# Keys and values made in each attention layer's opening instead of in a block of their own

## What was changed

The block `context` is gone. Each attention layer loads the context and its own wk and wv, splits them, makes keys and values in its opening, stores them in DRAM and reads them back. The first layer takes keys between the transposes of x, and values between the scores of tile 0. The second layer loads and splits wk, wv and the context during the last chunks of the MLP's last tile, makes keys and values before the first transposes of x, and splits wo before them. The first x tile comes in four loads. The fills of the spare rows and of the order list move to the end of the first opening's transfers.

```diff
...
-def context(nc, ctx_t, wk, wv, bk, bv, k_out, v_out, order, spare_rows):
...
-def attention(core, layer, x_in, x_out, wq, wo, bq, k_dram, v_dram, row_dram):
+def attention(core, layer, x_in, x_out, ctx_t, wq, wk, wv, wo, bq, bk, bv, k_dram, v_dram, row_dram, fills):
...
-    OPENING = [(XT, i) for i in range(4)] + [(QT, i) for i in range(4)] + [(XT, i) for i in range(4)]
+    KEYS_4, VALUES_2, XT_0_4, QT_4, XT_4 = (
+        [(kind, i) for i in range(n)] for kind, n in ((KEY, 4), (VALUE, 2), (XT_0, 4), (QT, 4), (XT, 4)))
+    OPENING = KEYS_4 + VALUES_2 + XT_0_4 + QT_4 + XT_4 if final else XT_0_4 + KEYS_4 + QT_4 + XT_4 + VALUES_2
+    BANK_0 = 2
+    KEYS_DONE, VALUES_DONE, FIRST_DONE, QUERY_DONE, SECOND_DONE = (
+        OPENING.index(use) + 1 for use in ((KEY, 3), (VALUE, 1), (XT_0, 3), (QT, 3), (XT, 3)))
+    PAIRS_4 = [score_bank[k // 2][:, k % 2 * TILE:(k % 2 + 1) * TILE] for k in range(KC)]
     N_OPEN, N_STEP = len(OPENING), len(FULL_STEP)
...
+    def store_keys(sp):
+        sp.wait_ge(free, KEYS_DONE)
+        sp.dma_start(k_dram.rearrange("p h g n -> p (h g n)"),
+                     k_all[:].bitcast(F32).rearrange("p h g n -> p (h g n)")).then_inc(kv_stored, 16)
+
+    def store_values(sp):
+        sp.wait_ge(free, VALUES_DONE)
+        for b in range(2):
+            sp.dma_start(v_dram[b].rearrange("p h n -> p (h n)"),
+                         v_all[:, b].bitcast(F32).rearrange("p h n -> p (h n)")).then_inc(kv_stored, 16)
+
     def sync(sp, mlp):
+        def load_weight(raw, w, done):
+            sp.dma_start(raw[:], w.rearrange("(k p) n -> p k n", p=P)).then_inc(done, 16)
+
+        def load_keys_weight():
+            for h in range(2):
+                sp.dma_start(wk_raw[:, 2 * h:2 * h + 2], wk[2 * P * h:2 * P * (h + 1), :].rearrange(
+                    "(k p) n -> p k n", p=P)).then_inc(k_in[h], 16)
+
+        def load_context():
+            sp.dma_start(c_raw[:], ctx_t.rearrange("(k p) n -> p k n", p=P)).then_inc(c_in, 16)
+
+        def load_biases():
+            sp.dma_start(bias_k[:, :], bk).then_inc(small_in, 16)
+            sp.dma_start(bias_q[:, :], bq).then_inc(small_in, 16)
+            sp.dma_start(bias_v[:, :], bv.to_broadcast([P, D])).then_inc(small_in, 16)
+
+        def load_first_x():
+            for i in range(SUB):
+                sp.dma_start(x[:, 0, i], xv[0][:, i]).then_inc(x_first[i], 16)
+
         if final:
+            sp.wait_ge(mlp.piece_done, mlp.ALL_PIECES - CH + 3)
+            load_keys_weight()
+            load_weight(wv_raw, wv, v_in)
+            load_biases()
             sp.wait_ge(mlp.w_ready, mlp.ALL_CHUNKS)
-            sp.dma_start(raw[:, 0], wq.rearrange("(k p) n -> p k n", p=P)).then_inc(w_in[0], 16)
-            sp.dma_start(raw[:, 1], wo.rearrange("(k p) n -> p k n", p=P)).then_inc(w_in[1], 16)
-            sp.dma_start(bias_q[:, :], bq).then_inc(small_in, 16)
+            load_weight(wq_raw, wq, w_in[0])
+            load_weight(wo_raw, wo, w_in[1])
+            sp.wait_ge(mlp.piece_done, mlp.ALL_PIECES - CH + 11)
+            load_context()
             sp.wait_ge(mlp.scattered_out, mlp.ALL_SCATTERED)
-            sp.dma_start(x[:, 0], xv[0]).then_inc(x_loaded[0], 16)
+            load_first_x()
             sp.dma_start(x[:, 1], xv[1]).then_inc(x_loaded[1], 16)
-            sp.wait_ge(cleared, 2)
-            load_k(sp, 0)
-            load_v(sp, 0)
         else:
-            sp.dma_start(x[:, 0], xv[0]).then_inc(x_loaded[0], 16)
-            sp.dma_start(raw[:, 0], wq.rearrange("(k p) n -> p k n", p=P)).then_inc(w_in[0], 16)
+            load_first_x()
+            load_context()
+            load_keys_weight()
+            load_weight(wq_raw, wq, w_in[0])
+            load_biases()
+            sp.dma_start(core.gate_in[:, :], core.gates.to_broadcast([P, 4])).then_inc(small_in, 16)
             sp.dma_start(x[:, 1], xv[1]).then_inc(x_loaded[1], 16)
-            sp.dma_start(core.gate_in[:, :], core.gates.to_broadcast([P, 4])).then_inc(small_in, 16)
-            sp.dma_start(bias_q[:, :], bq).then_inc(small_in, 16)
-            sp.dma_start(raw[:, 1], wo.rearrange("(k p) n -> p k n", p=P)).then_inc(w_in[1], 16)
-            sp.wait_ge(cleared, 2)
-            load_k(sp, 0)
-            load_v(sp, 0)
-        for t in range(2):
-            sp.dma_start(res[:, t], xv[t]).then_inc(res_loaded[t], 16)
+            load_weight(wv_raw, wv, v_in)
+            sp.wait_ge(k_ready, KC)
+            load_weight(wo_raw, wo, w_in[1])
+        store_keys(sp)
+        sp.wait_ge(kv_stored, 16)
+        sp.wait_ge(cleared, 2)
+        load_k(sp, 0)
+        sp.dma_start(res[:, 0], xv[0]).then_inc(res_loaded[0], 16)
+        sp.wait_ge(w_ready, 1)
+        sp.dma_start(res[:, 1], xv[1]).then_inc(res_loaded[1], 16)
+        store_values(sp)
+        sp.wait_ge(kv_stored, 48)
+        load_v(sp, 0)
         if final:
             sp.wait_ge(w_ready, 2)
             for r in range(3):
                 sp.dma_start(rows[:, r, :], row_dram[r:r + 1, :].to_broadcast([P, D])).then_inc(rows_in, 16)
+        else:
+            fills(sp)
 
         def step(s):
             if s.has_w:
...
+    def context_hi(act):
+        act.wait_ge(c_in, 16)
+        act.activation(c_hl[:, 0], c_raw[:], ACT.Copy).then_inc(c_split, 1)
+
+    def keys_hi(act, h):
+        act.wait_ge(k_in[h], 16)
+        act.activation(wk_hl[:, 0, 2 * h:2 * h + 2], wk_raw[:, 2 * h:2 * h + 2], ACT.Copy).then_inc(k_split, 1)
+
+    def values_hi(act, h):
+        if h == 0:
+            act.wait_ge(v_in, 16)
+        act.activation(wv_hl[:, 0, 2 * h:2 * h + 2], wv_raw[:, 2 * h:2 * h + 2], ACT.Copy).then_inc(v_split, 1)
+
+    def context_lo(dve):
+        dve.wait_ge(c_split, 1)
+        dve.tensor_tensor(c_hl[:, 1], c_raw[:], c_hl[:, 0].bitcast(F32), ALU.subtract).then_inc(c_ready, 1)
+
+    def keys_lo(dve, k):
+        dve.wait_ge(k_split, k // 2 + 1)
+        dve.tensor_tensor(wk_hl[:, 1, k], wk_raw[:, k], wk_hl[:, 0, k].bitcast(F32),
+                          ALU.subtract).then_inc(k_ready, 1)
+
+    def values_lo(dve, k):
+        dve.wait_ge(v_split, k // 2 + 1)
+        dve.tensor_tensor(wv_hl[:, 1, k], wv_raw[:, k], wv_hl[:, 0, k].bitcast(F32),
+                          ALU.subtract).then_inc(v_ready, 1)
+
+    def early_scalar(act, j):
+
+        if j in (10, 11):
+            keys_hi(act, j - 10)
+        if j in (12, 13):
+            values_hi(act, j - 12)
+        if j == 14:
+            context_hi(act)
+
+    def early_vector(dve, j):
+
+        for k in {11: (0, 1), 12: (2, 3)}.get(j, ()):
+            keys_lo(dve, k)
+        for k in {13: (0, 1), 14: (2, 3)}.get(j, ()):
+            values_lo(dve, k)
+        if j == 15:
+            context_lo(dve)
+
...
-            norm_stats(0, 0, 1)
-            weights_lo(0, wq_hl)
-            norm_stats(1, 1, 1)
-            for k, (kind, a) in enumerate(OPENING):
-                if k == 4:
-                    dve.wait_ge(small_in, 16 if final else 32)
-                lo_half(kind, a, k, k + 1)
-            if not final:
-                dve.wait_ge(core.made, 4)
-            softmax_shift(0, 0, 0, 0)
-            for i in range(1, SUB):
-                softmax_shift(0, 0, 0, i)
-                softmax_sum(0, 0, i - 1)
-            softmax_sum(0, 0, SUB - 1)
-            weights_lo(1, wo_hl)
-            dve.wait_ge(core.gate_done, 1)
             if final:
+                weights_lo(0, wq_hl)
+                weights_lo(1, wo_hl)
+                dve.wait_ge(small_in, 48)
+                for use in KEYS_4:
+                    open_lo(*use)
+                norm_stats(0, 0, 1)
+                for b in range(2):
+                    add_bias_v(b)
+                for use in VALUES_2:
+                    open_lo(*use)
+                norm_stats(1, 1, 1)
+                for use in XT_0_4 + QT_4 + XT_4:
+                    open_lo(*use)
+                softmax_shift(0, 0, 0, 0)
+                for i in range(1, SUB):
+                    softmax_shift(0, 0, 0, i)
+                    softmax_sum(0, 0, i - 1)
+                softmax_sum(0, 0, SUB - 1)
+                dve.wait_ge(core.gate_done, 1)
                 dve.wait_ge(rows_in, 48)
                 for r, by in enumerate((1, 3, 3)):
                     dve.tensor_scalar(rows[:, r, :], rows[:, r, :], gate[:, by:by + 1], None,
                                       ALU.mult).then_inc(rows_done, 1)
+                return
+            norm_stats(0, 0, 1)
+            context_lo(dve)
+            for k in range(KC):
+                keys_lo(dve, k)
+            weights_lo(0, wq_hl)
+            for use in XT_0_4:
+                open_lo(*use)
+            dve.wait_ge(small_in, 64)
+            for use in KEYS_4:
+                open_lo(*use)
+            norm_stats(1, 1, 1)
+            for k in range(KC):
+                values_lo(dve, k)
+            for use in QT_4[:2]:
+                open_lo(*use)
+            weights_lo(1, wo_hl)
```

(160 more changed lines are left out.)

174 lines of the change are left out of this document (107 added, 67 removed).

## What the kernel has to compute

```python
def attention(x, ctx, Wq, Wk, Wv, Wo, bq, bk, bv):     # 16 heads of 32; layer 0 has no biases and a causal mask
    q = layernorm(x) @ Wq + bq                          # 4096 x 512
    k, v = ctx @ Wk + bk, ctx @ Wv + bv                 # 256 x 512 each, for all four sequences
    p = softmax(q @ k.T * 32 ** -0.5)                   # per head, 64 keys
    return (p @ v) @ Wo

x = x + tanh(g_xattn[0]) * attention(x, ctx, layer 0)
x = x + tanh(g_ffn[0]) * ffn(layernorm(x))              # shared expert, and one of two experts by token
x = x + tanh(g_xattn[1]) * attention(x, ctx, layer 1)
x = x + tanh(g_ffn[1]) * (layernorm(layernorm(x)) * ln_g + ln_b)
```

## The kernel as it stood

| what | us |
|---|---|
| median of three runs | 2253.72 (2253.70 to 2254.57) |
| the profiled execution's own time | 2253.34 |
| its span in the trace | 2251.6 |
| TensorE matrix products busy | 2137.7 (95%) |
| VectorE busy | 1010.5 (45%) |
| ScalarE busy | 902.2 (40%) |
| GpSimd busy | 907.1 (40%) |

### One profiled run, no edit

The page is one execution under the profiler, slowest core; times in us unless marked ns, Lnnn a source line. Parts: engine busy times, 40 slices in busy tenths (PEclk is TensorE's granted clock), DMA queues, the critical chain, the costliest instruction groups (busy, mean ns, idle before and its releaser), DMA issues.

```text
span 2251.6 us, 28907 instructions
## 1 busy us (share of the span) xinstructions
PE 2137.7 (95%) x10308; PEld 1790.6 (80%) x10308; DVE 1010.5 (45%) x1678; ACT 902.2 (40%) x1341; POOL 907.1 (40%) x795
## 2 busy tenths in 40 slices
PE   4899999999999999999999999999999995799995
PEld 3688887888888888888788888888888884688884
DVE  4788887433332332332222322222222123899985
ACT  3444544423232232222444444444444443355452
POOL 1222123400000000005565575665665761378785
PEclk8899999999999999999999999999999997899997
DMA  7222241420220201203543443443443443121312
GB/s 264 63 84 80 69 134 73 169 84 1 75 75 0 75 34 40 75 0 76 159 136 110 139 154 113 144 146 106 149 130 109 153 120 129 57 62 62 120 43 75
DMA packets 112708, 218.75 MB, mean 97 GB/s; under 512 B 36456, under 2 KB 36985, under 8 KB 112380
## 3 DMA queue, kind: packets, MB, share of 16 engines
q1 hardware_dynamic: 103452, 191.03, 26.9%
q0 software_dynamic: 9184, 26.76, 3.4%
HBM read 177.88 MB, written 39.88 MB: 97 GB/s over the span
## 4 chain that ended last, share of the span: by engine, by line
PE 87%; DVE 5%; POOL 2%; DMA 2%; issue 1%; ACT 1%; SPq 0%; DVEq 0%; POOLq 0%
PE bank L119 16%; PE bank L121 16%; PE bank L120 16%; PE pair L120 11%; PE pair L119 11%; PE pair L121 11%; PE bank L843 2%; POOL order L1138 1%; PE pair L1396 1%; PE bank L788 1%; DMA x_tiles<-x 1%; DVE a_top L670 1%; DVE a_mass L677 1%; DVE a_prob L672 1%; DVE a_stats L652 0%
## 5 line engine op out<-in xcount | busy, mean ns | idle before, releaser
L1082 DVE TENSOR_TENSOR ml_h<-pair,ml_h 128x512 fp32r<-128x512 f32 (+1 forms) x272 | 183.7, 675 | 966.5 <-ACT pair L1230 964.5
L1230 ACT ACTIVATE ml_h<-pair,ml_b 128x512 fp32r<-128x512 f32 (+1 forms) x272 | 184.0, 677 | 874.5 <-PE pair L121 874.5
L119 PE MATMUL bank<-ml_w,ml_h 128*128 128x512 f32 x1056 | 415.2, 393 | 4.0 <-DVE ml_h L1082 4.0
L119 PE MATMUL pair<-xt,ml_w 128*128 128x512 f32 (+1 forms) x1088 | 417.0, 383 | 0.0
L121 PE MATMUL pair<-xt,ml_w 128*128 128x512 f32 (+1 forms) x1088 | 416.9, 383 | 0.0
L120 PE MATMUL pair<-xt,ml_w 128*128 128x512 f32 (+1 forms) x1088 | 416.9, 383 | 0.0
L121 PE MATMUL bank<-ml_w,ml_h 128*128 128x512 f32 x1056 | 412.0, 390 | 0.0
L120 PE MATMUL bank<-ml_w,ml_h 128*128 128x512 f32 x1056 | 412.0, 390 | 0.0
L1074 POOL TENSOR_TENSOR ml_w<-ml_stage,ml_w 128x1024 fp32r<-128x1024 f32 x160 | 383.8, 2399 | 0.0
L119 PEld LDWEIGHTS pair<-xt,ml_w 128*128 128x128 f32 x1088 | 204.7, 188 | 40.6
L120 PEld LDWEIGHTS pair<-xt,ml_w 128*128 128x128 f32 x1088 | 204.7, 188 | 40.4
(11 more groups left out here) (172 smaller groups left out, 3329.2 us busy)
## 6 DMA issues: line engine op xcount, KB each, us to landing
ml_stage<-w_all SPq DMA_DIRECT2D x160, 512.5 KB, 3.6
x_tiles<-x SPq DMA_DIRECT2D x24, 1024.0 KB, 5.7
a_res<-x SPq DMA_DIRECT2D x16, 1024.0 KB, 7.7
ml_other<-w_all SPq DMA_DIRECT2D x32, 256.5 KB, 5.9
ml_res<-x SPq DMA_DIRECT2D x8, 1024.0 KB, 5.6
x1s<-ml_res SPq DMA_DIRECT2D x8, 1024.0 KB, 4.3
x<-a_res SPq DMA_DIRECT2D x7, 1024.0 KB, 4.4
out<-a_res SPq DMA_DIRECT2D x7, 1024.0 KB, 4.5
```

What stands on the lines that cost most here:

```text
L119: pe.matmul(out, w[0], x[1], start=start, stop=False)
L1082: dve.tensor_tensor(h_hl[:, j % 2, 1, 0:n], hid_bank[j % 2][:, 0:n], h_hl[:, j % 2, 0, 0:n].bitcast(F32), ALU.subtract).then_inc(hid_ready, 1)
L1230: last = act.activation(dst, hid_bank[j % 2][:, 0:n], ACT.Relu, bias=b1[:, j:j + 1])
```

## Expected

TensorE sets the pace in the long stretches but stands still at the start and the second layer's opening. Sum: 2253.7 - 42.7 (block) + 10.7 (first opening) - 14 (second opening) = 2207.7, say 2208 us; range 2197 to 2219.

## On the chip

New time over old: 0.9865, so faster.

The changed kernel takes 2223.23 us (median of four runs, 2221.12 to 2226.61) against 2253.84 us for the kernel before in the same set of runs. The ratio is 0.9865 with a 95% interval of 0.9848 to 0.9882. The forecast was 2208 us: the direction was right, but the gain is 30.6 us and not 46.

The account below looks back on a forecast made before the run.

Parts of the forecast that it names:

- the 42.7 us block: Start of the kernel: the context block ahead of the first x tile's load goes, taking 42.7 us off.
- 10.7 us for splits and values: First layer's opening: 10.7 us put back as its loss for work moved in from the block.
- the first pair near 69 us: First layer's opening: the transpose of probabilities comes near 69 us, 32 us earlier.
- 12.8 us of VectorE's time: First opening: context 1.4, wk and wv 2.8 each, wo 2.8, values about 3; some fits into waits.
- the loads came in time at 380 GB/s: First opening: 3.5 MB of x, context, wk and wq take some 9 us at 380 GB/s, early enough.
- The slower kernel that was named: First opening's chain costs 50 us and more, splits hold up the last MLP tile: 2262 us; slower 0.03.
- the first layer's next x tile is queued behind the value reload and the fills, which may hold VectorE for some 2 us: First opening: the next x tile's load waits behind other transfers, holding VectorE for some 2 us.
- The added splits in the last MLP tile should fit beside the products: Last MLP tile: the added splits run beside the products; no time was added for them.
- 14 us for the second opening: Second layer's opening: transpose near 1931 instead of 1944.90, 14 us saved by wo's split, early x tile and quartered x.
- The split of wo and the load behind it: Second opening: wo's split (2.77 us) leaves the chain and the next x tile (7.60 us) is loaded early.

## Afterwards

### Why the prediction was right in direction and 15 us off in size

**The main cause of the gain is that the first layer's opening no longer stands behind the block.** The mark is the second pair of transposes of probabilities in the first layer's first step: it came at 106.38 us before and at 81.13 with the change, so 25.25 us of the 28.4 us between the two traces are gained there. With the second layer's part of the change alone, and the block kept for the first layer, it came at 94.57 us and the kernel took 2236.61 us. So 11.8 us come from a block without the second layer's products, and 13.4 from the first layer's keys and values moving into its opening. (The whole times differ by 13.4 as well, 2236.61 against 2223.23, but only because the other stretches, each off by up to 3.6 us, cancel.) Everything behind the first opening nets 3 us: 9.3 gained in the untouched middle and the second opening, 6.2 lost in the last MLP tile and the end.

By the two traces the gain is 17.6 us short of the 46 forecast: 6.8 in the first opening, 5.3 in the second, 4.8 in the last MLP tile and 0.8 in the rest.

**Right: the first opening up to its first pair of transposes.** The forecast took off the 42.7 us block, put back 10.7 us for splits and values, and set the first pair near 69 us. It came at 67.23, with 8.7 us put back. The splits did fit largely into waits (12.8 us of VectorE's time was forecast for them), and the loads came in time at 380 GB/s. How the 10.7 is made up of splits, waits and the x tile below was not said, so the near hit tests the sum and not its terms. The slower kernel that was named, by an opening of 50 us and more, did not come.

**The step that failed: "the first layer's next x tile is queued behind the value reload and the fills, which may hold VectorE for some 2 us".** The mechanism was right and the term far too small: up to the second pair of transposes the first opening lost 17.4 us against the 10.7 of the forecast. VectorE stood for 12.15 us before that tile's statistics. In VectorE's order they come ahead of the splits of the next queries, which free the buffer for TensorE's fourth query product, so TensorE idled 6.67 us and then ran that product at a granted clock of 0.50, its 1.2 GHz (5.5 us from 75.84; 3.3 us before, from 103.21). The load was issued only when the values had been stored (3.62 us), their reload issued (62.40 to 65.0) and three fills issued (to 66.5), and took 7.25 us itself; the forecast had let most of that run beside the softmax, but VectorE's softmax was over by 61. With the load issued behind the keys' reload instead, the second pair came 6.2 us behind the first instead of 12.8 to 13.9, and the kernel took 2215.31 us.

**Missing: the last MLP tile.** "The added splits in the last MLP tile should fit beside the products" was right about splits (VectorE's first one came behind the wait told here) and left out the loads. Four weights of 1 MB were fetched while GpSimd gathered the tile's residual rows. VectorE waited 5.70 us for the rows instead of 1.96, and the tile's 42.66 us, from VectorE's first split of hidden values to its residual sums, became 47.42. With the second layer's weights held back until the rows had come it took 42.66 again. That two queues share the transfer engines is what the Trainium skill says ("DMA: Bandwidth & Descriptors", section "Queues, rings and completion order"): each transfer engine takes turns between the queues that have work for it, a packet at a time. The trace agrees in that the gather took 7.4 us beside the loads and 3.6 without them.

**Too large: 14 us for the second opening; it was 8.75.** The split of wo and the load behind it were rightly taken as its main part: with wo split behind the softmax again the opening took 76.38 us instead of 68.79. But two things were not counted. The scaling of three rows, which before the change ran in the wait for the late x tile, now stands on VectorE's path for 3.41 us; it took 1.28 before, and now runs while GpSimd multiplies the probabilities. And the x load was issued 8.45 us behind the start of that tile's residual sums instead of 5.36, because GpSimd's last scatter was held up beside VectorE's splits of wq and wo; the first query product came 27.1 us behind the sums' start, 26.3 before. With these splits moved later the load was issued at 5.36 again and that product came at 25.8, but the opening still took 69.21 us, since the first query then ran in part at the lower clock; that the two things make up the missing 5.3 us is therefore not shown. Some of the 8.75 is luck: the first query of this opening took 3.8 us from its first product to its split in the changed kernel, at full clock, but 5.0 to 6.2 us at a granted clock of 0.53 to 0.68 in six of the eight traces, the one before the change (5.3) among them. The forecast also took the transposes at 1944.90 for the first pair, as at 101.24. They are the second; the first pair came at 1931.40 before and at 1907.67 after.

With the x tile early and the weights behind the gather the kernel took 2214.29 us, inside the range of 2197 to 2219 that was given. In its trace the first opening gives 33.2 us (32 were forecast), the second 4.5 (14 were forecast) and the untouched stretch between the first opening and the last MLP tile 1.5: what is left to 2208 lies in the second opening. Most of this recovery is the x tile's. Holding the weights back mostly moved the time in this kernel: the last tile and the opening behind it took 115.7 us together, against 116.0 with the x tile early alone.

### What to carry to other kernels

When work moves from a block of its own into a pipeline, follow the one queue that issues the transfers, and ask of each load what now waits in front of it: a store, a reload and a fill that nobody needs soon cost some 7 us here because an input needed soon stood behind them. Loads brought forward into a busy stretch are free only if no transfer on the critical path runs beside them; read what that stretch already fetches. Judge a load that is put back by its stage and the next one together, as the wait can reappear there. And before a row is used as a landmark, make sure that it is the same instruction in both places.

### What the hardware showed that was not expected

GpSimd's small copy (0.19 us alone) took 1.43 us beside VectorE's split of a 128 x 2048 weight and ended within 0.1 us of it, and the issue of the scatter behind it took 2.87 us instead of 1.00 beside the next split. With the splits moved away both were short again (0.21 and 1.00 us); with only the split of wo moved behind the softmax the copy beside the split of wq still took 1.44 us and the issue 1.00. The Trainium skill gives a rule ("SBUF — State Buffer", section "SBUF: two separate sides"): VectorE and GpSimd share a pair of memory ports that one of them holds for a whole instruction, and a VectorE operation with two inputs from that memory is among those that hold it, against a GpSimd operation that reads there. The traces agree with it for the copy; what held the issue is not shown apart.

The query products behind the second opening's idle time did not regain full clock at the same moment in all executions: in the changed kernel the granted clock was 0.97 in the 5 us in which they began, and with VectorE's splits of wq and wo moved behind the x statistics it was 0.52. TensorE had stood idle before both, for 9.6 and 8.5 us before the transposes ahead of them. In the second kernel this took back the 1.3 us by which they had started earlier. The length of the idle time alone doesn't decide it: with the second layer's part alone TensorE had stood idle for 9.8 us and the clock was 0.50 in the 5 us from 1885. What decides it is left open.
